# Routed expert tiles of a cross-attention and mixture-of-experts kernel: token rows loaded by transposing DMAs instead of plain DMAs and TensorE transposes

**Profiler page.** The page is one execution under the profiler, slowest core; times in us unless marked ns, Lnnn a source line. Parts: engine busy times, 40 slices in busy tenths (PEclk is TensorE's granted clock), DMA queues, the critical chain, the costliest instruction groups (busy, mean ns, idle before and its releaser), DMA issues.

```text
span 447.8 us, 11121 instructions
## 1 busy us (share of the span) xinstructions
PE 357.4 (80%) x2920; PEld 267.1 (60%) x2921; DVE 312.6 (70%) x1044; ACT 223.1 (50%) x653; POOL 231.5 (52%) x284
## 2 busy tenths in 40 slices
PE   0799988899988624999997999999999999994000
PEld 0466666576666412776675777777777777872000
DVE  4578789899896873668744667676777677672386
ACT  1457676666554426655563555555555455553000
POOL 1557675568888887717710444544545445444000
PEclk9996685655655556999999999999999999998555
DMA  8711212112333332314533334443444344420997
GB/s 291 247 49 58 89 51 95 53 63 88 119 121 121 129 131 93 120 42 138 193 105 93 115 120 140 121 138 115 127 131 126 122 128 136 133 72 5 341 348 242
DMA packets 40324, 57.68 MB, mean 129 GB/s; under 512 B 5296, under 2 KB 32179, under 8 KB 40294
## 3 DMA queue, kind: packets, MB, share of 16 engines
q1 hardware_dynamic: 33382, 39.47, 28.3%
q0 software_dynamic: 6912, 17.84, 11.3%
HBM read 34.86 MB, written 24.53 MB: 133 GB/s over the span
## 4 chain that ended last, share of the span: by engine, by line
PE 56%; POOL 16%; DVE 8%; issue 7%; DMA 5%; SPq 5%; ACT 2%; DVEq 0%; POOLq 0%; ACTq 0%
PE bank L681 21%; PE bank L693 15%; PE bank L687 6%; POOL slot_rows L1337 5%; PE bank L755 4%; SPq L415 4%; POOL r L1319 3%; DMA x_all<-x_dram 3%; POOL v L1317 2%; DMA w<-ranked 2%; PE bank L563 2%; PE bank L608 2%; PE bank L589 2%; POOL x_all L1299 2%; POOL trs L1311 2%
## 5 line engine op out<-in xcount | busy, mean ns | idle before, releaser
L1364 POOL DMA_INDIRECT ranked<-ctx_all,idx x80 | 78.7, 984 | 107.2 <-ACT ctx_all L548 105.4
L693 PE MATMUL bank<-w,hT 88*128 (+1 forms) x672 | 91.9, 272 | 1.3 <-DVE hT L1252 1.3
L681 PE MATMUL bank<-w,ctx_all 128*128 x480 | 84.7, 313 | 0.5 <-DVE ctx_all L1260 0.5
L1337 POOL DMA_INDIRECT slot_rows<-rows_all,slot_k x64 | 65.4, 1022 | 26.9 <-issue 16.7
L693 PEld LDWEIGHTS bank<-w,hT 88*128 88x128 f16 x672 | 63.2, 97 | 16.2 <-issue 1.9
L504 ACT ACTIVATE silu<-bank 128x176 f32<-128x176 f32 x112 | 35.5, 317 | 68.7 <-PE bank L681 68.6
L1105 DVE SCALAR_TENSOR_TENSOR hid<-bank,silu 128x176 f32<-128x176 f32 x112 | 38.2, 341 | 43.1 <-ACT silu L504 42.8
L509 ACT ACTIVATE hh<-hid 128x176 f16<-128x176 f32 x112 | 38.9, 348 | 33.4 <-DVE hid L1105 33.0
L681 PEld LDWEIGHTS bank<-w,ctx_all 128*128 128x128 f16 x480 | 43.6, 98 | 17.0 <-issue 0.6
L1252 DVE COPY hT<-bank 88x512 f16<-88x512 f16 x80 | 33.7, 421 | 26.6 <-PE bank L687 21.5
L687 PE MATMUL bank<-hal,hh 128*88 128x128 f16 x448 | 44.6, 221 | 8.2 <-DVE hh L1109 5.6
(11 more groups left out here) (142 smaller groups left out, 633.3 us busy)
## 6 DMA issues: line engine op xcount, KB each, us to landing
ctx_all<-slot_rows SPq DMA_DIRECT2D x80, 144.0 KB, 2.1
w<-ranked SPq DMA_DIRECT2D x16, 512.0 KB, 8.7
wst<-w_dram SPq DMA_DIRECT2D x18, 352.0 KB
wst<-w_dram SPq DMA_DIRECT2D x18, 176.0 KB
slot_rows<-pad_rows SPq DMA_DIRECT2D x17, 144.0 KB
x_all<-x_dram SPq DMA_DIRECT2D x4, 512.0 KB, 8.0
out_dram<-x_all SPq DMA_DIRECT2D x4, 512.0 KB, 6.6
ctx_all<-ctx_dram SPq DMA_DIRECT2D x1, 1536.0 KB, 10.9
```

The source lines that it names most:

```text
L681: i = mm(U[j][:, 0:UP1], xt(2 * part + k), w[:, span(wcol + (2 * wpart + k) * UP1, UP1)], start=k == 0 and (wpart, part) == (0, 0), stop=k ...
L693: i = mm(y[:, 0:T], hT[:, j, (2 * part + k) * P:(2 * part + k + 1) * P], w[0:FC, span(wcol + W13 + (2 * wpart + k) * T, T)], start=start a ...
L1337: G.indirect_dma_start(scatter_rows, bass.IndirectOffsetOnAxis(ap=slot_k[:, b * TOPK + k:b * TOPK + k + 1], axis=0), rows32[:, b * ROW32:( ...
L1364: G.indirect_dma_start(ranked, bass.IndirectOffsetOnAxis(ap=idx[:, m:m + 1], axis=0), y_sb[:, m, :], None, bounds_check=TOPK * TOKENS - 1, ...
```

**Timings so far.**

| | us |
|---|---|
| time, median of 3 runs | 452.8 (451.13 to 454.69) |
| time of the profiled execution | 449.63 |
| its span in the trace | 447.8 |
| PE, PEld busy in the span | 357.4, 267.1 |
| DVE, ACT, POOL busy | 312.6, 223.1, 231.5 |
| PE busy in 244 to 412 us (168 us, where most of the 80 tiles lie) | 160.72 |

**Reference program.**

```python
x = x + xattn(layernorm(x), ctx_2048, ...)          # 16 batches of 128 x 256, latent 64
x = x + ffn(layernorm(x), ...)

def ffn(x):                                          # xt: 2048 tokens x 256
    scores = softmax(xt @ Wg.T)                      # 16 experts, 4 groups; top 2 groups, then top 4 experts
    combine = zeros((T, E)).at[arange(T)[:, None], topi].add(weights)
    h = silu(einsum('td,eid->eti', xt, W1)) * einsum('td,eid->eti', xt, W3)   # INTER = 176
    y = einsum('etd,te->td', einsum('eti,edi->etd', h, W2), combine)
    z = silu(xt @ Ws1.T) * (xt @ Ws3.T) @ Ws2.T      # the shared experts
    return y + z
```

**Change tried.** The plain load into a ring of four is replaced by two DMAs for each tile on the same queue: one transposes the first 1,024 bytes of each of the 128 rows, seen as 512 f16 values, straight into the layout that the up multiplication reads (`xT`, now a ring of eight); the other copies the 32 words behind them into `meta`. TensorE's transposes of the rows, and DVE's two copies for each tile, are gone. A load now waits until the tile eight before it has gone through the up multiplication and its result has been scaled by ACT.

```diff
         meta = reuse(MR * META)
-        xg32 = reuse(RING * ROW32)
-        xg = xg32.bitcast(F16).rearrange("p (j c) -> p j c", j=RING)
-        xg32 = xg32.rearrange("p (j c) -> p j c", j=RING)
-        xT = reuse(2 * 2 * P).bitcast(F16).rearrange("p (j c) -> p j c", j=2)
+        xT = reuse(MR * 2 * P).bitcast(F16).rearrange("p (j k t) -> p j k t", j=MR, k=4)
...
+        def tile_count(t, m):
+            return 4 * (t - m) + 32
...
-            def load_tile(t, v, r):
-                if not isinstance(t, int) or t >= RING:
-                    sp.wait_ge(RS["xt_ready"][v], ring_count("xt_ready", t - RING, v))
-                sp.dma_start(xg32[:, v, :], scatter_rows[bass.ds(r, P), :]).then_inc(RS["xg_in"][v], 16)
+            def load_tile(t, m, r):
+                if not isinstance(t, int) or t >= MR:
+                    sp.wait_ge(EX["up_mm"], t - MR + 1)
+                    sp.wait_ge(EX["y_ready"], t - MR + 1)
+                rows = scatter_rows[bass.ds(r, P), :]
+                sp.dma_start_transpose(xT[:, m, :, :], rows[:, 0:T].bitcast(F16)).then_inc(tile_in[m], 16)
+                sp.dma_start(meta[:, m * META:(m + 1) * META], rows[:, T:ROW32]).then_inc(tile_in[m], 16)
...
+                    act.wait_ge(tile_in[(step_v - 3) % MR], tile_count(t, (step_v - 3) % MR))
                     A(idx[:, m:m + 1], meta[:, span(e + (at + NE), 1)], ACT.Copy)
...
-                if has(s, 0):
-                    ready("xg_in", 0)
-                    for q in range(4):
-                        i = tr(X16[v % 2][:, q * P:(q + 1) * P], xg[:, v, q * P:(q + 1) * P], ident16)
-                    i.then_inc(EX["xt_mm"], 1)
                 if has(s, 1):
-                    ready("xt_ready", 1)
-                    up(EX["up_mm"], k, lambda q: xT[:, k, q * P:(q + 1) * P], weights.of[step_v - 1])
+                    m = (step_v - 1) % MR
+                    pe.wait_ge(tile_in[m], tile_count(s - 1, m))
+                    wait(pe, EX["h_ready"], s - 2)
+                    up(EX["up_mm"], k, lambda q: xT[:, m, q, :], weights.of[step_v - 1])
...
-                if has(s, 0):
-                    dve.wait_ge(EX["xt_mm"], s + 1)
-                    wait(dve, EX["up_mm"], s - 1)
-
-                    wait(dve, EX["y_ready"], s - MR + 1)
-                    at = step_v % MR * META
-                    V.tensor_copy(meta[:, at:at + META], xg32[:, v, T:ROW32])
-                    V.tensor_copy(xT[:, v % 2, :], X16[v % 2]).then_inc(RS["xt_ready"][v], 16)
```

More of the change, by code:

```diff
@@ L251, in build @@
         EX = {n: sem(f"ex_{n}") for n in FFN}
-        LAG = {"xg_in": 0, "xt_ready": 1, "hlo_ready": 3, "hT_ready": 3}
+        LAG = {"hlo_ready": 3, "hT_ready": 3}
         RS = {n: [sem(f"ex_{n}{m}") for m in range(RING)] for n in LAG}
@@ L266, in build @@
         y_out = [sem(f"y_out{m}") for m in range(YR)]
+        tile_in = [sem(f"tile_in{m}") for m in range(MR)]
         FIRST = 8
@@ L393, in _ @@
             sp.wait_ge(S["table_ready"], 1)
-            def load_tile(t, v, r):
-                if not isinstance(t, int) or t >= RING:
-                    sp.wait_ge(RS["xt_ready"][v], ring_count("xt_ready", t - RING, v))
-                sp.dma_start(xg32[:, v, :], scatter_rows[bass.ds(r, P), :]).then_inc(RS["xg_in"][v], 16)
[L400 to L406, removed]
+            def load_tile(t, m, r):
[5 more added lines that the diff above has]
+                sp.dma_start(meta[:, m * META:(m + 1) * META], rows[:, T:ROW32]).then_inc(tile_in[m], 16)
+            for t in range(MR):
+                if t % 4 == 0:
+                    first = load_four(sp, row_i[:, t:t + 4], SLOTS)
+                load_tile(t, t, first[t % 4])
+            with sp.Fori(MR, NT - MR + 1, MR) as t:
+                for m in range(MR):
+                    if m % 4 == 0:
+                        first = load_four(sp, row_i[:, span(t + m, 4)], SLOTS)
+                    load_tile(t + m, m, first[m % 4])
             for m in range(YR):
```

**Effect.** Change in run time: +2.9%.

| | before | after |
|---|---|---|
| time, median (runs) | 452.5 us (10) | 465.8 us (10) |
| range | 450.61 to 455.41 | 463.56 to 467.56 |
| span of the profiled execution | 447.8 | 461.9 |
| first load of a routed tile to first load of the results | 234.6 to 412.6 | 234.5 to 426.3 |

The kernel became slower: ratio 1.0286, 95% interval 1.0256 to 1.0315. The whole loss lies in the routed stage: it starts at the same place and takes 191.8 us in place of 178.0, 13.8 us more, beside 13.3 us more in the medians.

The account below looks back on a forecast made before the run. The prediction took TensorE to bound the routed stage: 452.8 us, less 17.6 for row transposes gone from 80 steps, plus 1.8 for a later first tile, gives 437 us, range 432 to 510.

Parts of the forecast that it names:

- TensorE bounded the stage: In the routed stage TensorE alone sets the pace, busy 160.72 of 168 us, with no other engine near.
- its row transposes were 0.22 us of each step: In each routed step of 2.00 us, a gap of 0.22 us holds the token-row transposes, which the change takes out.
- the 1.78 us forecast: A routed step on TensorE should fall from 2.00 to about 1.78 us without the token-row transposes.
- only the rate counts: For the routed loads, latency several times 2.1 us stays hidden, so only the rate of loading matters.
- The sum: On the routed stage's DMA engines, all traffic takes 0.76 us of a step, leaving about 1.0 us more per tile.
- The counter-case: Transposing loads at a quarter of the plain rate or below: about 2.2 us a tile, 469 us; chance of slower 0.43.
- the 0.47 us reckoned for a plain tile: On the load queue, packets for one plain tile of 144 KB take about 0.47 us.
- the factor of three: A transposing load of a routed tile was taken to cost up to three times the plain one, which fits.
- a ring of eight hides the latency: In the routed stage loads run about five steps ahead, hiding a latency several times the present 2.1 us.
- The allowance of 1 to 2 us for a later first tile: At the start of the routed stage, a later first tile adds 1 to 2 us, entered as 1.8.
- The gain of 17.6 us: In the routed stage, 80 steps each lose 0.22 us of row transposes, 17.6 us less in all.

**Why the prediction was wrong.**

The main cause of the slowdown is that SP, which issues the loads, became the bottleneck. One transposing DMA occupies its sequencer for 1.20 us, where the plain load of the kernel before took 0.33 us, and the second DMA for 0.43 us more; with the instructions that test for free buffers and the register loads that is 2.25 us a tile, against 2.03 us at which tiles passed before (59 scatters in 120 us). The issues (ns min/median/max, first and last start in us), first of the kernel before, then of the changed one, whose small load is L404:

```profile
L398 SPq DMA_DIRECT2D ctx_all<-slot_rows x80: 332/333/355, 234.6 to 395.0; - x80
```

```profile
L403 SPq DMA_TRANSPOSE ctx_all<-slot_rows x80: 1188/1197/2256, 234.5 to 414.2; - x80
...
L404 SPq DMA_DIRECT2D ctx_all<-slot_rows x80: 401/428/937, 236.1 to 415.6; - x80
```

Before, SP spent 105.6 us of the stage in waits for a free buffer; in the changed kernel it spent none. The first to the last load of a routed tile went from 234.6 to 395.0 us before and from 234.5 to 414.2 after, 19.3 us more; 5.5 us of that came back behind the last load (12.1 in place of 17.6 us to the loads of the results), probably because no loaded tiles stand waiting for TensorE any more. That leaves the 13.8 us by which the stage grew, and the time grew by 13.3. Three runs, each an edit of the changed kernel, show the cause. With only the small load handed from SP to ACT the kernel took 442.8 us, with the transposing DMAs untouched. With register loads added to SP alone it took 484.3 us. With half of the bytes transposed (the low parts of the rows left out) it stayed at 465.1 us, because the issue stayed at 1.18 us. Why one transposing DMA takes SP 1.20 us to issue stays open.

Point by point:

- **That TensorE bounded the stage, and that its row transposes were 0.22 us of each step, was right.** Where loads come in time, most steps are the 1.78 us forecast: in the changed kernel with plain loads in place of the transposing ones (its rows are then not transposed) the chain of waits goes from one hidden transpose at 308.61 us to the next at 310.39.
- **The step that failed was "only the rate counts", read as the rate of the DMA engines.** The sum left them 1.0 us a tile to spare, and that was so: with a busy share of 0.48 in the changed kernel, and 0.61 with the small load on ACT, they never were full. But a load has a second rate, that at which its queue's engine can issue it. The trace of before had the plain one, 333 ns on SP, and the sum had no term for it. A transposing DMA of unknown issue time and a second DMA for each tile were put on one queue, with 1.78 us for both, their waits and their registers; they took 2.25 us.
- **The counter-case had the right side and the wrong mechanism.** It had the transposing transfer at a quarter of the plain rate and gave 469 us, near the 465.8 measured; but that nearness is luck, as the bytes were not the cause. The time that all packets of the queue took rose only from 28.3% of 447.8 us to 31.4% of 461.9 us, 127 to 145 us. Spread over 80 tiles that is an estimated 0.23 us more than the 0.47 us reckoned for a plain tile: half as much again and not four times, inside the factor of three that the sum allowed.
- **That a ring of eight hides the latency was right.** The transposing load landed in a median of 2.8 us where the small one was taken off SP, against 2.1 us for the plain one before, and TensorE then didn't wait for it in the steady steps (the waits are shown below).
- **The allowance of 1 to 2 us for a later first tile was not needed.** The first result was scattered at 247.5 us, against 248.8 in the kernel before.
- **The gain of 17.6 us was too large even without SP in the way.** With plain loads in the changed kernel, 0.33 us each to issue, the time was 442.4 us, 9.1 us below the 451.5 us of the kernel before, timed beside it, and not 17.6; in the profiled executions the stage took 167.9 us in place of 178.0. The pace was 120 / 63 = 1.90 us a tile and not 1.78.

For that last point, the chain of waits in the changed kernel with plain loads, over four steps:

```profile
308.61 0.23 PE bank L696 x4
308.84 0.90 PE bank L690 x6
309.73 0.66 PE bank L702 x6
310.39 0.23 PE bank L696 x4
310.62 0.90 PE bank L690 x6
311.51 0.66 PE bank L702 x6
312.17 0.33 issue
312.50 0.42 PE bank L696 x4
312.91 0.90 PE bank L690 x6
```

At 312.17 us, and again 7.6 us later, after four steps, TensorE has a gap of 0.33 us (0.31 the second time) in which it waits for nothing that the profile shows, and the transposes after it take 0.42 in place of 0.23 us. The waits of TensorE from 270 to 390 us (total, times, longest), first in the kernel before, then in the changed one with plain loads, then with transposing loads and the small load on ACT:

```profile
PE bank L687 <- issue: 1.7, 2, 0.9
```

```profile
PE bank L696 <- issue: 5.7, 14, 1.0
```

```profile
PE bank L707 <- issue: 6.0, 15, 1.0
```

Every fourth step TensorE's sequencer reads four weight addresses into registers (ns min/median/max, first in the kernel before, then with plain loads):

```profile
L331 PEldq TENSOR_LOAD <-exp_i x24: 331/336/519, 240.5 to 403.2; - x24
```

```profile
L333 PEldq TENSOR_LOAD <-exp_i x24: 328/508/575, 243.9 to 396.2; - x24
```

The read itself became longer, 508 ns at the median in place of 336; why is not known. Before, almost none of that reached the matmuls; in the shorter steps it does, 0.33 + 0.19 = 0.52 us every four tiles, 0.13 us a tile, which is what separates 1.90 from 1.78. That the register read is what opens the gap is read from its place and its period; no run took it away.

The Trainium skill (Advanced Engine Details and Errata, X-Bar Transpose (TRN2)) says that transpose DMAs on this chip are as fast as regular ones. The runs bear that out only as far as the transfers could keep up with TensorE: the kernel with transposing loads and the small load on ACT and the kernel with plain loads both took 442 to 443 us. In time on the DMA engines the two differ: at the same pace of 63 tiles in 120 us, with the same bytes to move, the engines were 0.61 busy with the transposing loads and 0.49 with the plain ones. For the issue it doesn't hold either: 1.20 against 0.33 us.

**What to carry to other kernels.**

A DMA has two prices, the time of its bytes on the DMA engines and the time of its instruction on the queue that issues it; in a stage with one load for each step, add up the second for every DMA on that queue, with waits and register loads, and compare it with the step. If the sum is longer than the step, moving one DMA to an engine with a gap in its step can do more than making the transfer smaller: here it took some 23 us off, and half of the bytes took off next to nothing (465.1 against 465.8 us). When work leaves the bottleneck engine, small things that its queue used to hide, such as register reads, come into the step and take back part of the gain.

**What the runs showed of the hardware.**

- The issue time of a transposing DMA hardly goes with its columns: 1.20 us for 128 rows of 512 f16 values, 1.18 us for 128 rows of 256. Whether it goes with the rows wasn't tried.
- A plain DMA of 16 KB issued by SP right behind a transposing one took 0.43 us at the median; the same DMA behind a plain one took 0.33 us, and on ACT's queue 0.34 us.
- Transposing loads kept the DMA engines busier than plain ones for the same bytes: 0.61 against 0.49 at 63 tiles in 120 us.
